# One tile per unit for the depthwise taps, a ring of four accumulator tiles, and the first seven tiles reordered

## The edit

The taps of each tile become a unit of its own: 16 instructions of 128x480 a tile, where a pair took 16 of 128x960. acc_sb keeps its size, but is addressed as a ring of four tiles, so that ScalarE's write of tile t waits for the split of tile t-4. x_sb gets 4 slots instead of 3, res_h and res_l 6 instead of 5. The loop begins at n = 7 instead of 6; in it VectorE does in each turn res2(n), the eight taps of tile n-2, the splits and res_low(n). The order of tiles 0 to 6 on all engines is written anew, with z, W1 and f1 in pieces between other work; f1 of tile 1 stands ahead of t1(4). The loads on SyncE's queue are reordered, and ScalarE's queue issues the loads of vecs and toep.

```diff
@@ -37,13 +37,13 @@
 WARM_UP = 7
 FF_LAG, LAST_LAG = 4, 5
 
-UNITS = [(0,), (1,)] + [(t, t + 1) for t in range(2, TILES - 2, 2)] + [(TILES - 2,), (TILES - 1,)]
+UNITS = [(t,) for t in range(TILES)]
 UNIT_OF = {t: i for i, unit in enumerate(UNITS) for t in unit}
 PAIR_PX = 2 * NPX
 assert all(t // 2 == unit[0] // 2 for unit in UNITS for t in unit)
 assert [t for unit in UNITS for t in unit] == list(range(TILES))
 
-X_SLOTS, XW_SLOTS, RES_SLOTS = 3, 3, 5
+X_SLOTS, XW_SLOTS, RES_SLOTS = 4, 3, 6
 TAPS = [(0, -1), (0, 1), (-1, -1), (-1, 0), (-1, 1), (1, -1), (1, 0), (1, 1)]
 CONV_STEPS = KC * len(TAPS)
 PASSES = [(0, 0), (1, 0), (0, 1)]
@@ -65,21 +65,6 @@
 
 def npx(t):
     return TILE_ROWS[t] * W
-
-
-def tap_parts(n):
-
-    for i, unit in enumerate(UNITS):
-        if n == unit[0] + 2:
-            return i, 0, len(TAPS) // len(unit)
-        if len(unit) == 2 and n == unit[0] + 3:
-            return i, len(TAPS) // 2, len(TAPS)
-    return 0, 0, 0
-
-
-def opens_pair(t):
-
-    return exists(t) and len(UNITS[UNIT_OF[t]]) == 2 and UNITS[UNIT_OF[t]][0] == t
 
 
 def wait_for(eng, sem, t, per_tile, more):
@@ -226,9 +211,9 @@
             return t1_sb[:, k, at:at + sum(TILE_ROWS[t] for t in tiles), 1 + dw:1 + dw + W]
 
         def acc(tiles, k=slice(None)):
-            pair = tiles[0] // 2
-            at = (TILE_AT[tiles[0]] - TILE_AT[2 * pair]) * W
-            return acc_sb[:, pair % 2, k, at:at + sum(npx(t) for t in tiles)]
+            slot = tiles[0] % 4
+            at = slot % 2 * NPX
+            return acc_sb[:, slot // 2, k, at:at + npx(tiles[0])]
 
 
         block = ctx.enter_context(nc.Block())
@@ -254,7 +239,6 @@
                     wait_slot(sp, out_stored, t - 2)
                     sp.dma_start(xres_sb[:, t % 2, :, 0:npx(t)], rows_of(x, t)).then_inc(xres_loaded[t % 2], 16)
 
-
             def store(o, first, stop):
                 if o < ADD_BY_DMA:
                     wait_slot(sp, x_added, o)
@@ -262,12 +246,6 @@
                     sp.wait_ge(out_added, KC * (o - ADD_BY_DMA) + stop)
                 sp.dma_start(rows_of(out, o)[:, slice(first, stop)], xres_sb[:, o % 2, slice(first, stop), 0:npx(o)]) \
                     .then_inc(out_stored[o % 2], 16)
-            def load_vec():
-                sp.dma_start(vecs[:, :], vec).then_inc(vecs_loaded, 16)
-
-            def load_toep():
-                sp.dma_start(toep_sb[:, :, :], toep).then_inc(toep_loaded, 16)
-
             def load_pi():
                 sp.dma_start(r_pi[:, :, :].rearrange("p k n -> p (k n)"), raw_pi).then_inc(pi_loaded, 16)
 
@@ -277,29 +255,30 @@
             def load_raw2():
                 sp.dma_start(raw2, raw_w2).then_inc(raw2_loaded, 16)
 
-            load_toep()
+            load_raw1()
+            load_xw(0)
             load_pi()
-            load_xw(0)
-            load_vec()
-            load_raw1()
             load_x(0)
+            load_xw(1)
             load_x(1)
-            load_xw(1)
             load_xw(2)
+            load_raw2()
             load_x(2)
+            load_xw(3)
             load_x(3)
-            load_raw2()
-            load_xw(3)
             load_x(4)
+            load_x(5)
             load_xw(4)
             load_xw(5)
+            load_x(6)
             load_xw(6)
+            load_x(7)
             load_xw(7)
-            load_x(5)
-            load_x(6)
-            load_x(7)
-            for n in range(5, TILES + LAST_LAG):
-                if n > 5:
+            load_xw(8)
+            store(0, 0, 2)
+            load_x(8)
+            for n in range(6, TILES + LAST_LAG):
+                if n > 6:
                     load_xw(n + 2)
                     load_x(n + 2)
                 o = n - LAST_LAG
@@ -461,34 +440,42 @@
             pe.wait_ge(zeros_set, 1)
             for _ in range(WARM_UP):
                 mm(t1_ps[0][:, 0:256], zeros[:, 0:128], zeros[:, 0:256], start=True, stop=True)
+            make_w1(0)
+            make_b1()
+            make_w1(1)
             z_stage(0)
-            make_w1(0)
-            make_w1(1)
+            z_stage(1)
             t1_stage(0)
-            z_stage(1)
-            make_b1()
-            z_stage(2)
+            z_stage(2, 0, 1)
             t1_stage(1)
             make_p(0)
             make_p(1)
-            t1_stage(2)
-            z_stage(3)
+            z_stage(2, 1, 2)
             make_w2(0)
             make_w2(1)
+            z_stage(3, 0, 1)
+            w1_stage(0, 0, 3)
+            z_stage(3, 1, 2)
+            w1_stage(0, 3, KE)
+            make_b_out()
+            t1_stage(2)
             z_stage(4)
-            w1_stage(0, 0, KE)
-            make_b_out()
             t1_stage(3)
-            z_stage(5, 0, 1)
-            w1_stage(1, 0, 1)
-            z_stage(5, 1, 2)
             post_stage(0)
             w2_stage(0)
-            w1_stage(1, 1, KE)
+            z_stage(5)
+            w1_stage(1, 0, 2)
+            z_stage(6)
+            w1_stage(1, 2, KE)
             t1_stage(4)
             post_stage(1)
             w2_stage(1)
-            for n in range(6, TILES + LAST_LAG):
+            w1_stage(2, 0, 3)
+            post_stage(2)
+            w1_stage(2, 3, KE)
+            t1_stage(5)
+            w2_stage(2)
+            for n in range(7, TILES + LAST_LAG):
                 t, s, u = n, n - 1, n - FF_LAG
                 t1_stage(s)
                 z_stage(t)
@@ -535,7 +522,7 @@
                     act.wait_ge(pads_zeroed, 2)
                 if t == FIRST_LATE:
                     act.wait_ge(pads_zeroed, 4)
-                wait_for(act, g1_l_done, 2 * (t // 2) - 3, 1, 1)
+                wait_for(act, g1_l_done, t - 4, 1, 1)
                 for k in range(KC):
                     wait_for(act, t1_ready, t, KC, 1 + k)
                     src = t1_ps[k][:, 0:npx(t)]
@@ -573,22 +560,6 @@
                 wait_for(act, out_ready, t - 1, KC, KC)
                 activation(g2_h[:, two, 0:npx(t)], g2_sb[:, two, 0:npx(t)], ACT.Copy).then_inc(g2_h_done, 1)
 
-            def copy_w1(k):
-                act.wait_ge(w1_made, k + 1)
-                activation(w1_hl[0][:, k, :], out_ps2[:, k, :], ACT.Copy).then_inc(w1_copied, 1)
-
-            def copy_p():
-                act.wait_ge(p_made, 2)
-                activation(r_p[:, :, :].rearrange("p k n -> p (k n)"), p_ps, ACT.Copy).then_inc(p_copied, 1)
-
-            def copy_post():
-                act.wait_ge(raw2_loaded, 16)
-                activation(post_hl[0][:, :, :], r_post, ACT.Copy).then_inc(post_split, 1)
-
-            def copy_w2(b):
-                act.wait_ge(w2_made, b + 1)
-                activation(flat(w2_hl[0])[:, b * 512:(b + 1) * 512], out_ps2[:, b, :], ACT.Copy) \
-                    .then_inc(w2_copied, 1)
             def take_out(t):
                 if not 0 <= t < ADD_BY_DMA:
                     return
@@ -600,40 +571,71 @@
                     activation(xres_sb[:, t % 2, k, 0:npx(t)], out_ps[k][:, 0:npx(t)], ACT.Identity,
                                bias=b_out[:, k:k + 1]).then_inc(out_taken, 1)
 
+            def copy_w1(k):
+                act.wait_ge(w1_made, k + 1)
+                activation(w1_hl[0][:, k, :], out_ps2[:, k, :], ACT.Copy).then_inc(w1_copied, 1)
+
+            def copy_p():
+                act.wait_ge(p_made, 2)
+                activation(r_p[:, :, :].rearrange("p k n -> p (k n)"), p_ps, ACT.Copy).then_inc(p_copied, 1)
+
+            def copy_post():
+                act.wait_ge(raw2_loaded, 16)
+                activation(post_hl[0][:, :, :], r_post, ACT.Copy).then_inc(post_split, 1)
+
+            def copy_w2(b):
+                act.wait_ge(w2_made, b + 1)
+                activation(flat(w2_hl[0])[:, b * 512:(b + 1) * 512], out_ps2[:, b, :], ACT.Copy) \
+                    .then_inc(w2_copied, 1)
+            def load_vec():
+                act.dma_start(vecs[:, :], vec).then_inc(vecs_loaded, 16)
+
+            def load_toep():
+                act.dma_start(toep_sb[:, :, :], toep).then_inc(toep_loaded, 16)
+
+            load_vec()
+            load_toep()
             bn_root()
             affine(0)
             copy_w1(0)
             res_high(0)
             affine(1)
             copy_w1(1)
+            res_high(1)
             take_t1(0)
-            res_high(1)
-            affine(2)
-            affine(3)
-            res_high(2)
             take_t1(1)
             copy_p()
-            take_t1(2)
+            affine(2)
+            copy_post()
             gelu1(0)
-            copy_post()
-            affine(4)
             copy_w2(0)
-            res_high(3)
+            res_high(2)
             copy_w2(1)
             gelu2(0, 0)
-            gelu1(1)
+            affine(3)
+            affine(4)
             gelu2(0, 1)
-            res_high(4)
+            res_high(3)
+            take_t1(2)
             take_t1(3)
             affine(5)
+            gelu1(1)
+            res_high(4)
             affine(6)
-            take_out(0)
             res_high(5)
```

(116 more changed lines are left out.)

## The computation

```python
h = (x - bn_mean) * (bn_gamma * rsqrt(bn_var + 1e-5)) + bn_beta
Y = rfft2(h, norm='ortho') * (alpha_real + 1j * alpha_imag)
h = irfft2(Y, s=(80, 80), norm='ortho')
res2 = h
t = conv1x1(h, pi_w, pi_b)                       # 256 -> 256
y = gelu(dwconv3(t, dw_w, dw_b))                 # depthwise 3x3, exact gelu
y = conv1x1(y, fpw_w, fpw_b)                     # 256 -> 256
y = gelu(conv1x1(y, ffn1_w, ffn1_b))             # 256 -> 512
y = conv1x1(y, ffn2_w, ffn2_b)                   # 512 -> 256
h = conv1x1(y, po_w, po_b) + res2
return conv1x1(h, post_w, post_b) + x
```

## Where the time went without the edit

| what | before |
|---|---|
| median of 3 runs | 269.54 us |
| the profiled execution's own time | 268.58 us |
| its span (slowest core, core 1) | 266.8 us |
| spans of the 8 cores | 263.9 to 266.8 us |
| TensorE busy | 256.6 us (96%) |
| VectorE busy | 211.9 us (79%) |
| ScalarE busy | 174.8 us (66%) |
| mean granted TensorE clock, by core | 0.986 to 0.994 |

### One profiled run, no edit

One profiled execution on the slowest core, in us unless ns is written; L12 is line 12 of the kernel. 1 busy time (PEld: TensorE's weight loads), 2 busy tenths in 40 slices (PEclk: granted clock), 3 DMA queues, 4 the chain that ended last, 5 costly groups with the idle time before them and its releaser, 6 DMA issues.

```text
span 266.8 us, 3515 instructions; the slowest of 8 cores (263.9 to 266.8 us)
## 1 busy us (share of the span) xinstructions
PE 256.6 (96%) x1310; PEld 225.1 (84%) x1310; DVE 211.9 (79%) x258; ACT 174.8 (66%) x258; POOL 16.1 (6%) x21
## 2 busy tenths in 40 slices
PE   8879997998999999999999999999999999999995
PEld 6469897897898898888988988889888888888895
DVE  0559999999968999579996699977898938698632
ACT  1486886848288767868586695766957496566550
POOL 1000000001010010100100101001010010101000
PEclk9979999799999999999999999999999999999999
DMA  6998835224607454274442544304115033254521
GB/s 133 268 244 236 219 74 149 76 73 83 165 5 165 128 103 118 74 160 136 75 149 76 89 116 86 105 0 74 74 13 137 0 55 96 30 136 96 144 88 49
DMA packets 13979, 28.67 MB, mean 107 GB/s; under 512 B 1107, under 2 KB 11979, under 8 KB 13835
## 3 DMA queue, kind: packets, MB, share of 16 engines
q1 hardware_dynamic: 10699, 22.72, 29.8%
q0 software_dynamic: 3264, 5.74, 14.3%
HBM read 21.90 MB, written 6.55 MB: 107 GB/s over the span
## 4 chain that ended last, share of the span: by engine, by line
PE 91%; DMA 3%; ACT 1%; issue 1%; SPq 1%; DVE 1%; ACTq 0%
PE out_ps L325 39%; PE f_ps L325 26%; PE t_ps L325 14%; PE z_ps L345 9%; DMA x_sb<-in_x 3%; PE out_ps L455 1%; PE f_ps L445 1%; PE f_ps L437 1%; PE out_ps L405 1%; ACT res_h L527 1%; ACT x_sb L518 0%; DVE res_l L722 0%; ACT g_sb L570 0%; DVE x_sb L716 0%; DVE xres_sb L774 0%
## 5 line engine op out<-in xcount | busy, mean ns | idle before, releaser
L749 DVE SCALAR_TENSOR_TENSOR acc_sb<-t_sb,vecs,acc_sb 128x960 f32<-128x960 f32 (+2 forms) x144 | 129.1, 951 | 2.2 <-ACT acc_sb L544 2.2
L570 ACT ACTIVATE g_sb<-f_ps,b 128x480 f32<-128x480 f32 (+1 forms) x56 | 35.6, 639 | 27.8 <-PE f_ps L325 27.6
L763 DVE TENSOR_TENSOR g_l<-g_sb,g_h 128x960 fp32r<-128x960 f32 (+1 forms) x28 | 30.9, 1106 | 17.8 <-ACT g_h L574 17.8
L325 PE MATMUL f_ps<-g_h,w_h 128*128 128x480 f32 (+1 forms) x112 | 42.4, 378 | 0.8 <-ACT g_sb L570 0.8
L325 PE MATMUL f_ps<-g_h,w_l 128*128 128x480 f32 (+1 forms) x112 | 41.4, 369 | 0.0
L325 PE MATMUL out_ps<-g_l,w_h 128*128 128x480 f32 (+1 forms) x112 | 41.4, 369 | 0.0
L325 PE MATMUL out_ps<-g_h,w_l 128*128 128x480 f32 (+1 forms) x112 | 41.3, 369 | 0.0
L325 PE MATMUL f_ps<-g_l,w_h 128*128 128x480 f32 (+1 forms) x112 | 41.3, 369 | 0.0
L325 PE MATMUL out_ps<-g_h,w_h 128*128 128x480 f32 (+1 forms) x112 | 41.1, 367 | 0.0
L345 PEld LDWEIGHTS z_ps<-toep_sb,xw_sb 120*128 120x128 f32 (+1 forms) x224 | 28.1, 197 | 1.1 <-issue 0.3
L554 ACT ACTIVATE acc_sb<-acc_sb 128x480 f32<-128x480 f32 (+1 forms) x28 | 15.7, 581 | 19.0 <-DVE acc_sb L749 19.0
(11 more groups left out here) (69 smaller groups left out, 367.9 us busy)
## 6 DMA issues: line engine op xcount, KB each, us to landing
x_sb<-in_x SPq DMA_DIRECT2D x12, 480.0 KB, 4.5
xw_sb<-in_xw SPq DMA_DIRECT2D x12, 480.0 KB, 5.7
out<-xres_sb SPq DMA_DIRECT2D x12, 480.0 KB, 2.7
xres_sb<-in_x POOLq DMA_DIRECT2D x11, 480.0 KB, 5.7
t_sb<-in_raw_w SPq DMA_DIRECT2D x1, 1024.0 KB, 9.9
g_sb<-in_raw_w SPq DMA_DIRECT2D x1, 768.0 KB, 7.6
xw_sb<-in_xw SPq DMA_DIRECT2D x2, 320.0 KB, 4.6
x_sb<-in_x SPq DMA_DIRECT2D x2, 320.0 KB, 6.0
```

The costliest lines, as they stand in the source:

```text
L325: ins = mm(dst, stat[i][a], mov[i][b], start=(first and i == 0 and p == 0), stop=(last and i == n - 1 and p == len(PASSES) - 1))
L570: activation(g2_sb[:, c, 0:npx(t)], f1_ps[c % 2][:, 0:npx(t)], ACT.Gelu, bias=b1[:, c:c + 1]).then_inc(gelu2_done, 1)
L749: stt(a, t1_rows(tiles, k, dh, dw), tap_w(dh, dw, k), a, ALU.mult, ALU.add) \
L763: tt(g2_l[:, two, 0:npx(t)], g2_sb[:, two, 0:npx(t)], g2_h[:, two, 0:npx(t)].bitcast(f32), ALU.subtract).then_inc(g2_l_done, 1)
```

## Timing with the edit

The kernel now needs 1.7% less time.

The changed kernel takes 264.13 to 264.75 us (median 264.4) against 268.58 to 269.54 us before (mean 269.1); the ratio is 0.9825, with a 95% interval of 0.9807 to 0.9844. The gain is 4.7 us, under 2% but far outside the noise. The profiled execution took 264.43 us. Its slowest core is again core 1, with a span of 262.7 us against 266.8.

A forecast was written before the change was run, and what follows sets the result against it. TensorE was taken to bound the kernel from about 70 us on; before t1(6), 5.7 us idle and the lowered clock made some 7 us, of which 4 were expected: 265.5 us, 8 in 10 between 262.6 and 269.2.

The forecast's parts named there:

- the loop can't be shortened: Loop: a turn takes 17.44 us with TensorE busy throughout and VectorE for 16.09, so the change can't shorten it.
- the short tap: VectorE: an unbroken tap at 480 pixels advances by about 0.63 us, against 1.13 at 960 and 0.46 at 320.
- VectorE's turn: Loop: VectorE needs about 15.6 us a turn with the pair split, under 17.44, so the loop stays TensorE's.
- 76 us of work in the head: Head: VectorE gets some 76 us of work from 13 us on; with 3 us idle it ends at about 92.
- the t1 of tile 6 at 86 to 88 us: End of the head: the turn of t1(6) can start near 86 to 88 us, against 91.96 before.
- The rival: Head into loop: VectorE's backlog delays res2(7) and splits by 5 us, TensorE waits, 271 us; no separate chance given.
- Splitting the pair lets tile 2 go on without tile 3: Head: splitting the pair frees tile 2 and moves eight long taps behind f1(1) and f1(2); no separate gain given.
- I expect 4 of the 7 us: Head: of some 7 us to be had before t1(6), 4 are expected as gain, giving 265.5 us.
- The 7: Head: TensorE's idle 1.3 + 1.9 + 1.7 + 0.8 = 5.7 us, with the lowered clock some 7 us to be had.
- the clock of 0.72 and 0.86: Head: TensorE's clock in the second half of 8 to 20 us, and from 40 to 50; counted in the some 7 us.
- 3.2 us of idle: Early head: TensorE idles 3.2 us from 8 to 20 us, counted as 1.3 + 1.9 of the 5.7 us idle.

## Afterwards

### Why the prediction came out as it did

**The measured outcome and its cause.** The kernel gained 4.7 us (264.4 against 269.1 us; ratio 0.9825, interval 0.9807 to 0.9844). The cause is that TensorE, which bounds the kernel, stops less and runs less often at a lowered clock before the t1 of tile 6. On the slowest core that product starts at 86.75 us instead of 91.96. Of the 5.2 us, 3.3 are idle time of TensorE (7.30 to 3.97 us), and 1.9 are the same 443 matmuls in less time. Neither the split of the pairs nor the new order brings this alone. With the tap units split, and the order and the loads of before, the kernel took 269.5 and 269.8 us; with the new order and loads but the pairs of tiles, 268.4 to 271.3 us. Both are the time of before.

**Why it takes both.** The old order had VectorE make the low part of res(3) behind the last taps of tile 1, done at 46.3 us, so TensorE stopped 1.74 us before t1(3) and then took 4.40 us for it instead of 2.64. In the new order it is done at 42.4 us, and the stop is gone. That order brings f1 of tile 2 forward to about 70 us, and with pairs its input is not there: the last tap of tiles 2 and 3 together ended at 73.3 us, TensorE stopped for 3.8 us and took 7.71 us for a product that takes 5.21 at full clock. With tile 2 as its own unit the stop is 0.14 us. In the old order, on the other hand, f1 of tile 2 was due at 78.9 us, and the pair's taps were over at 74.7 us and its tile 2 split at 77.6 us, so splitting the pair freed nobody.

**What was right.** The prediction held that the loop can't be shortened: a turn takes 17.4 us before and after, with TensorE full. It priced the short tap at 0.63 us and VectorE's turn at 15.6 us. Ten short taps in a row advanced VectorE from 87.25 to 93.54 us, 0.63 us each, and it was busy 15.8 us in the later turns. It gave VectorE 76 us of work in the head from 13 us on, with 3 us idle, done near 92 us, and put the t1 of tile 6 at 86 to 88 us; measured were 76.7 us of work, 3.9 us idle, 93.5 us and 86.75 us. The rival, that VectorE's backlog would stop TensorE in the first turns of the loop and make it 271 us, did not come: VectorE was full for all of the first turn, and TensorE had no stop in seven turns.

**The step that failed: what frees the head, and how much of it comes back.** The prediction took the gain from the pair: "Splitting the pair lets tile 2 go on without tile 3". It gave the new order of the head no part of its own. But no product of the old head waited for the pair, and with the pair split alone the stop of 1.74 us stood as before and the time was 269.5 to 269.8 us. What ended that stop came with the new order, and the split is only what keeps the new order from stopping for 3.8 us elsewhere.

The size was not worked out either. "I expect 4 of the 7 us" is a flat share. The 7 are themselves low: the rows behind them have 5.7 us idle, and the clock of 0.72 and 0.86 over 4.12 and 8.26 busy us is about 2.3 us more (an estimate from these rows), 8 in all. The head returned 5.2 us, and unevenly. After 44 us the 1.74 us and a stop of 0.77 us ahead of f1(1) went whole, 2.35 us of idle net and 1.8 us of slow clock, though VectorE worked without a break there: an engine that is full can still hand over everything in time, if the order of its queue is right. Before 44 us, where the sum counted 3.2 us of idle, the slowest core got only 1.1 us back, since a new stop of 1.28 us stands ahead of t1(1), which then took 4.40 us. The other wrong term is the tail, which the sum put at nothing and which took 1.1 us back. So the spans differ by 5.2 - 1.1 = 4.1 us, nearly the 4 of the forecast, by luck: one term was too low by 1.2 us and another was missing with 1.1. The time of 265.5 us was 1.1 us too high. The gain of 1.75% lies within the 2% that the forecast gave 0.65.

**What it missed altogether.** First, the tail: the new loop of VectorE puts the split of tile 12's first gelu behind eight short taps of tile 13, which stops TensorE for 0.97 us; from the last t1 to the end the kernel takes 1.1 us longer. With that one instruction moved ahead of the taps the stop was gone, the product behind it took 5.20 instead of 5.44 us, and the kernel took 261.9, 263.8 and 264.1 us. Second, the loads: the prediction did not price them at all. With the old order of the loads under the new order of the products the kernel took 273.9 and 275.1 us, because the first weights were there only at 9.8 us and TensorE, now with nothing ahead of them, stopped for 3.2 us and on the slowest core ran at half clock until past 24 us. The slots alone, put back, cost about 1 us at most (265.4 us).

**What stays open.** How the 5.2 us would split between parts can't be given, since neither part gained by itself. Which pieces of the new head order are needed was not tried one by one, and the new loads under the old order of the products were not tried at all; that the order of VectorE's instructions ends the stop before t1(3), and not the new loads or slots, is read from the two traces; no run changes only that.

### What to carry to other kernels

Read the head of a pipelined kernel as a chain of deadlines: for each input of the bounding engine, when it is due and what stands ahead of it in the maker's queue. A finer unit pays only where its consumer is brought forward to meet it, and a new order of the consumer pays only if units and loads can follow; test the two apart before crediting either. Count a stop of TensorE with the slow products that may follow it: here they cost 2.5 us after a stop of 3.8 and 1.8 us after one of 1.74, and nothing after some others.

### What the runs showed of the hardware

Short stops of TensorE were followed by a lowered clock, though not each of them. After 1.28 us t1(1) took 4.40 us, after 1.74 us t1(3) took 4.40, both instead of 2.62 to 2.64; after 3.8 us f1(2) took 7.71 instead of 5.21. Ahead of the 1.74 us TensorE had made only products of one column for 1.7 us. On another core of the changed kernel a stop of 1.16 us at the same place ahead of t1(1) was followed by none (granted clock 1.00 from 20 to 30 us, against 0.83 on the slowest core). In the kernel before, a stop of 1.30 us ahead of W1 was followed by none (W1 took 3.70 us, against 3.78 us for only half of it at the low level); the next stop, of 1.91 us ahead of t1(0), was (0.72 from 14 to 20 us). After the 0.97 us in the tail no lower level shows (granted clock 1.00, 5.44 instead of 5.20 us). After a stop of 3.2 to 3.4 us at the very start, in the runs with the old loads, the granted clock stood at 0.50, the 1.2 GHz level, from 10 to 24 us on the slowest core, although TensorE was busy for 13.8 to 14.0 us of that time; on another core of one of these runs, after 1.80 us, it stayed at 1.00. In the slow stretches 480 columns started every 0.40 us, at full clock every 0.22 us (2.62 us for 12). The Trainium skill ("TensorE: Matmul & The Clock Gate", section "Wait — 56ns, not 53.3ns?") gives the time from one matmul to the next as its number of columns over 1.2 GHz at the low level, and over 2.4 GHz plus about 2.5 ns at the high one. An estimate from it for 480 columns is 0.400 and 0.203 us: the trace agrees with the first, and its 0.218 us at full clock is 8% longer than the second.

A DMA that waits for a semaphore held up the ones behind it in SyncE's queue: in the run with the old loads and slots, two loads of x occupied SyncE for 21.1 us, and the weights behind them were issued at 26.9 us. The Trainium skill ("DMA: Bandwidth & Descriptors", section "Anatomy of one DMA — SWDGE (gpsimd) path") says that a wait on a semaphore happens on the issuing sequencer, before the transfer is handed out; the trace agrees for SyncE's queue, with those 21.1 us.
